# Local attention in a six-layer decoder: TensorE's products of a step put in another order, and exp written to SBUF

## The chip, the cores and the metric

The kernel runs on one core of one Trainium2 chip. The metric is the device time of one execution in microseconds (us). All numbers below are for one core.

## What is computed

32 sequences of 128 tokens with 128 channels pass a decoder: a causal self-attention with 16 small heads, a cross-attention, and then six layers of local attention and a gated MLP. The time goes mostly into the local attention of the six layers (16 heads of 64, window 32):

```python
def attn_layer(x, Wqkv, qs, ksc, Wo):
    q, k, v = split(x @ Wqkv)                     # 16 heads of 64
    q = l2norm(q) * qs;  k = l2norm(k) * ksc
    q = q * cos * scale + rotate_half(q) * sin * scale
    k = k * cos / scale + rotate_half(k) * sin / scale
    sim = einsum('bhwie,bhwje->bhwij', bq, bk2) * 8.0
    sim = where(mask, -finfo.max, sim)            # a band of 32 keys back
    out = einsum('bhwij,bhwje->bhwie', softmax(sim, -1), bv2)
    return out @ Wo

for i in range(6):
    x = attn_layer(shift_tokens(x), ...) + x
    x = ffn_layer(shift_tokens(x), ...) + x
```

## The kernel before

All activations stay in SBUF for the whole run. One *group* is four heads of one sequence, so a sequence has four groups and a layer 128. One *step* of the local attention (`win_step`, `windowed`) takes in a new group and works on up to eight older ones at once, each at another stage; the class `WIN` holds how many steps behind each stage lies. A layer has 128 steps and nine more that drain (`WIN_DRAIN`); the last two of these also start the MLP. Each engine has its own `win_step`, a list of calls in the order of its queue, and they meet at semaphores (`c_...`) alone. So the order of the calls is the order of the work.

For one group:

- TensorE projects q and k (`win_project`, three products of 512 columns into `proj_ps`) and v (`win_values`, three of 256). Weights and input are split in a high and a low part of type fp32r. All these products are recorded on line 653.
- VectorE multiplies by cosines (`win_cos`, L1301) and sines (`win_sin`, L1309). GpSimd adds the two (`win_rotate`, L1051, tile `rotated`). ScalarE squares the projection (`win_square`, L937), VectorE reduces that to norms (`win_norms`, L1317 and L1322), GpSimd raises the norms of two groups at once to the power −1/2 (`win_rnorm`, L1059, odd steps) and scales two groups with it (`win_unit`, L1071, even steps).
- Three steps on, TensorE transposes the result (`win_heads`, L646) and ScalarE copies it to `qk_t` (L928).
- Five steps on, `win_scores` writes the band mask into a PSUM bank, as a product of a bf16 identity with the bf16 mask of 512 columns (L688), and adds 16 products of a 64 by 64 tile of the array (L696: 8 with 64 and 8 with 96 columns, recorded as pairs). VectorE takes the maximum (`win_max`, L1329).
- Six steps on, ScalarE takes exp of the bank, in place in PSUM, in four calls of 128 columns that also give the sums (`win_exponentials`, L946). VectorE takes the reciprocal (L1336), multiplies the bank by it and writes `prob` in SBUF (`win_scale`, L1341). TensorE transposes `prob` (`win_turn_probs`, L707), ScalarE copies that (L963).
- Seven steps on, TensorE multiplies values (`win_sum_values`, L722, a 128 by 32 tile of the array), ScalarE copies (L957), and eight steps on comes the product with `wo_sb` (`win_project_out`, L744).
- Once in four steps the next input is transposed (`win_turn_next`, L629 and L630, `tok` by a product with the identity and a shift), copied (`win_copy_next`, L917) and split (`win_split_next`, L1282), and the finished sequence is added to `y` (`win_add`, L1348).

The scores of a group wait until the bank, used two groups before, is free:

```python
if has(it * STEPS + j - WIN.scores - 2):
    pe.wait_ge(c_scaled, m - 1)
```

In the first phase, before the layers, `add_direct` (L1258) adds `head_out` to `x`, both in SBUF, and `divide` (L1205) multiplies a PSUM bank by `rsum`; GpSimd computes `kz_parts` (L1041) beside them.

Of the kernel before, what the change touches and what calls it, by code (L numbers as in the profile page):

```python
# [15 lines left out]
BF16 = mybir.dt.bfloat16  # L16
# [5 lines left out]
P = 128  # L22
# [51 lines left out]
WIN_DRAIN = 9  # L74
# [71 lines left out]
def build(nc, x_in, ctx_in, a_w, a_m, b_wq, b_bq, b_wk, b_bk, b_wv, b_bv, b_wo, b_bo, wqkv, q_scale, k_scale,  # L146
          wo, ln_g, ln_b, w1, b1, w2, b2, const_d, out):
    with ExitStack() as stack:
# [14 lines left out]
        masks_b = sb("masks_b", [P, 2, P], BF16)  # L163
# [337 lines left out]
        def _(pe):  # L501
# [82 lines left out]
            def scores(phase, it, j):  # L584
                if here(it, j, LAG.scores):
                    g = phase * GROUPS + it * STEPS + j - LAG.scores
                    jl = (j - LAG.scores) % STEPS

                    pe.wait_ge(s_kz_ready, g + 1)
                    if phase == A:  # L590
                        nc.tensor.matmul(score_ps[jl % 2][:, :].rearrange("q (h k) -> q h k", h=HG), ident_b[:, :],
                                         masks_b[:, 0, :].unsqueeze(1).to_broadcast([P, HG, P]), start=True, stop=False,
                                         skip_group_check=True)
                    nc.tensor.matmul(score_ps[jl % 2][:, :], qk_parts[jl % 2][:, 0, :],
                                     kz_parts[jl % 2][:, :, :].rearrange("d h k -> d (h k)"),
                                     start=(phase == B), stop=False, skip_group_check=True).then_inc(s_scores, 1)
# [80 lines left out]

            def win_scores(layer, it, j):
                if here(it, j, WIN.scores):
                    m = layer * GROUPS + it * STEPS + j - WIN.scores  # L680
                    jl = (j - WIN.scores) % STEPS
                    e = jl % 2
                    if e == 0:
                        pe.wait_ge(c_qk, m + 2)
                    if has(it * STEPS + j - WIN.scores - 2):

                        pe.wait_ge(c_scaled, m - 1)
                    nc.tensor.matmul(score_ps[e][:, :].rearrange("q (h k) -> q h k", h=HG), ident_b[:, :],  # L688
                                     masks_b[:, 1, :].unsqueeze(1).to_broadcast([P, HG, P]), start=True, stop=False,
                                     skip_group_check=True)  # L690
                    rows = slice(e * DH, (e + 1) * DH)
                    for jj in range(HG):
                        src = qk_t[(jl - e) % 4 + jj // 2]
                        for lower, keys in ((0, slice(0, DH)), (DH, slice(WINDOW, P))):
                            q0, k0 = (jj % 2) * P + lower, (2 + jj % 2) * P
                            last = nc.tensor.matmul(score_ps[e][lower:lower + DH, jj * P + keys.start:jj * P + keys.stop], src[rows, q0:q0 + DH],  # L696
                                                    src[rows, k0 + keys.start:k0 + keys.stop], start=False, stop=False,
                                                    skip_group_check=True, tile_position=(e * DH, lower))
                    last.then_inc(c_scores, 1)
# [53 lines left out]
            def win_step(layer, it, j):  # L753
                win_project(layer, it, j)
                win_values(layer, it, j)
                win_sum_values(layer, it, j)
                win_heads(layer, it, j)
                win_scores(layer, it, j)
                win_turn_probs(layer, it, j)
                win_project_out(layer, it, j)  # L760
                win_turn_next(layer, it, j)

# [80 lines left out]
        def _(act):  # L843
# [95 lines left out]
            def win_exponentials(layer, it, j):  # L939
                if here(it, j, WIN.exp):  # L940
                    m = layer * GROUPS + it * STEPS + j - WIN.exp
                    jl = (j - WIN.exp) % STEPS
                    act.wait_ge(c_top, m + 1)
                    for h in range(HG):
                        at = score_ps[jl % 2][:, h * P:(h + 1) * P]
                        last = nc.scalar.activation(at, at, ACT.Exp, bias=top[jl % 2][:, h:h + 1], accum_out=psum_raw[jl % 2][:, h:h + 1])  # L946
# [18 lines left out]
            def win_step(layer, it, j):  # L965
                win_exponentials(layer, it, j)
                win_square(layer, it, j)
                win_copy_values(layer, it, j)
                win_copy_heads(layer, it, j)
                win_copy_probs(layer, it, j)  # L970
                win_copy_next(layer, it, j)
# [164 lines left out]
        def _(dve):  # L1136
            dve.wait_ge(s_const_in, 16)
            nc.vector.tensor_copy(ident_b[:, :], ident)
            nc.vector.tensor_copy(masks_b[:, 0, :], const("causal"))
            nc.vector.tensor_copy(masks_b[:, 1, :], const("band")).then_inc(s_cast_done, 1)  # L1140
# [147 lines left out]
            def win_split_next(layer, it, j):  # L1288
                if j % NG == 0 and here(it, j, 4) and here(it, j, -NG):
                    b = it * 2 + j // NG + 1  # L1290
                    win_split(layer, b, (j // NG + 1) % 2)
# [39 lines left out]
            def win_scale(layer, it, j):  # L1331
                if here(it, j, WIN.scale):
# [5 lines left out]
                    if has(it * STEPS + j - WIN.scale - 2):  # L1338

                        dve.wait_ge(c_pturn, m - 1)  # L1340
                    nc.vector.tensor_tensor(prob[jl % 2][:, :, :], score_ps[jl % 2][:, :].rearrange("q (h k) -> q h k", h=HG),  # L1341
                                            rsum[jl % 2][:, :].unsqueeze(2).to_broadcast([P, HG, P]), ALU.mult).then_inc(c_scaled, 1)

            def win_add(layer, it, j):
                if j % NG == 0 and here(it, j, WIN.out + NG):
                    b = it * 2 + (j - WIN.out - NG) // NG
# [3 lines left out]
            def win_step(layer, it, j):  # L1350
                win_cos(layer, it, j)
                win_sin(layer, it, j)
                win_split_next(layer, it, j)
                win_add(layer, it, j)
# [3 lines left out]
                win_max(layer, it, j)  # L1358

# [127 lines left out]
```

## Time and profile before

| | |
|---|---|
| median of 3 runs | 4872.94 us (4870.26 to 4893.98) |
| the profiled execution | 4869.8 us |
| its span | 4867.9 us |
| mean granted clock of TensorE, share of full speed | 0.972 |
| busy over the span: TensorE, its weight loads, VectorE, ScalarE, GpSimd | 94%, 75%, 80%, 75%, 69% |

The span is what the profiler recorded; the execution's time holds 1.9 us more around it. A timeline row gives the start of an instruction from the span's beginning, its duration, engine, line and tiles; "x16" is a merged run of 16. Matmuls overlap, so the distance between two starts tells what TensorE spends on one, not its duration.

### The profile page before, as it was taken

To read this page: it belongs to the slowest core of one execution; us is meant where nothing else is said; L and a number is where in the kernel's file an instruction comes from. 1 tells how busy PE (TensorE), PEld (TensorE's weight loads), DVE (VectorE), ACT (ScalarE), POOL (GpSimd) and SP (SyncE) were. 2 spreads that over 40 slices of the span, in tenths; PEclk is the share of its full clock that TensorE was granted. 3 is DMA by queue.
4 is the path that set the end of the run, shared out by engine and by line. 5 is a ranking of instruction groups with operands and counts; after the bars stand their busy time and mean duration, and the time that the engine had idled before them with its cause. 6 is when DMAs were issued, how large, how long until landed. Compare 5 with 4: busy or idle time off the path is not lost.

```text
span 4867.9 us, 138187 instructions
## 1 busy us (share of the span) xinstructions
PE 4566.6 (94%) x47712; PEld 3649.3 (75%) x47712; DVE 3885.9 (80%) x10444; ACT 3637.3 (75%) x11719; POOL 3378.7 (69%) x2451
## 2 busy tenths in 40 slices
PE   7999996999988999989999889999799998899997
PEld 7988885777766777767777667777577776677776
DVE  7998887888867888778888778887688887788886
ACT  6877884888856888748888558888388886588884
POOL 4443336888847888658888568888488886688882
PEclk9999997999999999989999999999899999999999
DMA  2000000000000000000000000000000000000000
GB/s 72 0 0 0 0 0 14 1 0 0 0 6 19 0 0 0 3 20 1 0 0 0 6 19 0 0 0 1 23 1 0 0 0 6 6 1 0 0 0 18
DMA packets 31372, 26.55 MB, mean 5 GB/s; under 512 B 10308, under 2 KB 23490, under 8 KB 31170
## 3 DMA queue, kind: packets, MB, share of 16 engines
q1 hardware_dynamic: 31170, 23.96, 1.7%
q8 instruction: 114, 1.87, 0.2%
q14 instruction: 88, 0.72, 0.0%
HBM read 21.85 MB, written 2.10 MB: 5 GB/s over the span
## 4 chain that ended last, share of the span: by engine, by line
PE 68%; DVE 17%; issue 9%; POOL 2%; ACT 1%; DVEq 1%; SPq 0%; ACTq 0%; DMA 0%; POOLq 0%
PE bank L653 15%; PE bank L696 9%; PE bank L707 9%; PE bank L646 7%; PE bank L744 7%; PE bank L722 7%; PE bank L809 4%; DVE by_sin L1309 3%; DVE prob L1341 3%; PE bank L688 2%; PE bank L823 2%; DVE qk_parts L1223 2%; DVE by_sin L1216 1%; PE bank L629 1%; DVE qk_t L1395 1%
## 5 line engine op out<-in xcount | busy, mean ns | idle before, releaser
L1051 POOL TENSOR_TENSOR rotated<-by_cos,by_sin 128x512 f32<-128x512 f32 x768 | 977.2, 1272 | 551.8 <-DVE by_sin L1309 412.5
L1059 POOL TENSOR_TENSOR rnorm<-norm2g,neg_half 128x16 f32<-128x16 f32 x384 | 1115.3, 2904 | 126.9 <-DVE norm2g L1322 126.9
L946 ACT ACTIVATE bank<-bank,top 128x128 f32<-128x128 f32 x3072 | 1044.5, 340 | 111.0 <-DVE top L1329 96.8
L1301 DVE TENSOR_TENSOR by_cos<-bank,rot_cos 128x512 f32<-128x512 f32 x768 | 531.1, 692 | 477.0 <-PE bank L653 477.0
L1071 POOL TENSOR_TENSOR rotated<-rotated,rnorm 128x512 f32<-128x512 f32 x768 | 787.3, 1049 | 0.5
L696 PEld LDWEIGHTS bank<-qk_t 64*64 64x64 f32 x12288 | 529.0, 133 | 242.5 <-issue 242.5
L937 ACT ACTIVATE squares<-bank 128x512 f32<-128x512 f32 x768 | 458.6, 597 | 313.1 <-DVE by_sin L1309 301.5
L696 PE MATMUL bank<-qk_t 64*64 64x64 f32 (+1 forms) x12288 | 674.0, 237 | 0.0
L946 ACT ACTIVATION_READ_ACCUMULATOR bank<-bank,top 128x1 f32 x3072 | 629.0, 205 | 0.0
L653 PE MATMUL bank<-wqkv_high,xt_high 128*128 128x512 f32 (+1 forms) x1536 | 598.9, 390 | 17.8 <-ACT vout L957 17.8
L963 ACT ACTIVATE prob_t<-bank 128x512 f32<-128x512 f32 x768 | 458.7, 597 | 200.5 <-PE bank L707 200.5
L1309 DVE TENSOR_TENSOR by_sin<-bank,rot_sin 128x256 f32<-128x256 f32 x1536 | 572.7, 415 | 0.0
L1341 DVE TENSOR_TENSOR prob<-bank,rsum 128x512 f32<-128x512 f32 x768 | 531.0, 691 | 41.1
L707 PE MATMUL bank<-cst,prob 128*128 128x128 f32 x3072 | 504.8, 287 | 46.8 <-DVE prob L1341 36.9
L1317 DVE TENSOR_REDUCE norm<-squares 128x8 f32<-128x512 f32 x768 | 518.8, 676 | 22.7 <-ACT squares L937 22.7
L653 PE MATMUL bank<-wqkv_low,xt_high 128*128 128x512 f32 (+1 forms) x1536 | 528.8, 344 | 0.0
L1329 DVE TENSOR_REDUCE top<-bank 128x4 f32<-128x512 f32 x768 | 525.2, 684 | 3.3 <-issue 1.4
L653 PE MATMUL bank<-wqkv_high,xt_low 128*128 128x512 f32 (+1 forms) x1536 | 525.8, 342 | 0.0
L646 PE MATMUL bank<-cst,rotated 128*128 128x128 f32 x3072 | 508.0, 288 | 18.2 <-POOL rotated L1071 18.2
L1041 POOL TENSOR_TENSOR kz_parts<-qk_parts,cst 128x512 fp32r<-128x512 f32 x256 | 266.1, 1039 | 363.1 <-DVE qk_parts L1223 363.1
L722 PE MATMUL bank<-prob_t,vout 128*32 128x128 f32 x12288 | 496.3, 279 | 13.5 <-ACT prob_t L963 13.5
L744 PE MATMUL bank<-wo_sb,vout 128*128 128x128 f32 x3072 | 473.3, 277 | 0.0
(143 smaller groups left out, 9280.7 us busy)
## 6 DMA issues: line engine op xcount, KB each, us to landing
wqkv_sb<-in_L_ffn_Wqkv_dram SPq DMA_DIRECT2D x36, 256.0 KB, 4.0
wo_sb<-in_L_ffn_Wo_dram SPq DMA_DIRECT2D x48, 64.0 KB, 1.9
out_dram<-y SPq DMA_DIRECT2D x8, 256.0 KB, 3.5
w_sb<-in_L_ffn_W_dram SPq DMA_DIRECT2D x6, 341.0 KB, 3.1
w_sb<-in_L_ffn_W_dram SPq DMA_DIRECT2D x12, 64.0 KB
cst<-in_constants_dram SPq DMA_DIRECT2D x1, 518.0 KB, 3.4
b_sb<-in_L_ffn_b_dram SPq DMA_DIRECT2D x1, 384.0 KB
w_sb<-in_L_ffn_W_dram SPq DMA_DIRECT2D x6, 42.5 KB
```

The costliest lines, as they stand in the source:

```text
L646: last = nc.tensor.transpose(heads_ps[:, k * P:(k + 1) * P], flat[:, k * P:(k + 1) * P], ident)
L653: last = nc.tensor.matmul(dst, a[slot][:, :], w[:, which, cols], start=(n == 0), stop=(n == 2))
L696: last = nc.tensor.matmul(score_ps[e][lower:lower + DH, jj * P + keys.start:jj * P + keys.stop], src[rows, q0:q0 + DH], src[rows, k0 + key ...
L707: last = nc.tensor.transpose(turn_c_ps[:, h * P:(h + 1) * P], prob[jl % 2][:, h, :], ident)
L722: last = nc.tensor.matmul(value_ps[PAD * jj:PAD * (jj + 1), half * P:(half + 1) * P], vout[jl - e + jj // 2][:, at:at + PAD], prob_t[jl % ...
L744: last = nc.tensor.matmul(acc_ps[:, 0:P], vout[(j - 1) % STEPS][:, half * P:(half + 1) * P], wo_sb[:, k * P:(k + 1) * P], start=(k == 0), ...
L946: last = nc.scalar.activation(at, at, ACT.Exp, bias=top[jl % 2][:, h:h + 1], accum_out=psum_raw[jl % 2][:, h:h + 1])
L1051: nc.gpsimd.tensor_tensor(rotated[j % 4][:, :, :, :], by_cos[j % 2][:, :, :, :], by_sin[j % 2][:, :, :, :], ALU.add).then_inc(c_rot, 1)
L1059: nc.gpsimd.tensor_tensor(rnorm[slot][:, :, :].rearrange("t g n -> t (g n)"), norm2g[slot][:, :, :].rearrange("t g n -> t (g n)"), neg_hal ...
L1071: nc.gpsimd.tensor_tensor(at, at, rnorm[slot][:, i, :].unsqueeze(2).to_broadcast([P, 2 * HG, DH]), ALU.mult).then_inc(c_unit, 1)
L1309: last = nc.vector.tensor_tensor(by_sin[j % 2][:, a, :, :].rearrange("t h (s d) -> t h s d", s=2), got[:, a], sines[:, a], ALU.mult)
L1341: nc.vector.tensor_tensor(prob[jl % 2][:, :, :], score_ps[jl % 2][:, :].rearrange("q (h k) -> q h k", h=HG), rsum[jl % 2][:, :].unsqueeze( ...
```

## The change

In TensorE's step the mask becomes a call of its own (`win_mask`), of type fp32r like the projections, and stands right behind them; then come all other products, and the two sets of transposes last. The scores' bank is now free when exp has been taken. exp writes to `prob` in SBUF, and so ScalarE now waits until `prob` was transposed; VectorE multiplies `prob` in place. In ScalarE's step the copy of the next input moves ahead of the copies of heads and probabilities. In VectorE's step the split of the next input and the sum into `y` move from behind the sines to the end of the step, and into the step before. The drain has eight steps.

```diff
-WIN_DRAIN = 9
+WIN_DRAIN = 8
...
-        masks_b = sb("masks_b", [P, 2, P], BF16)
+        causal_b = sb("causal_b", [P, P], BF16)
+        ident_r = sb("ident_r", [P, P], F32R)
+        band_r = sb("band_r", [P, P], F32R)
...
+            def win_mask(layer, it, j):
+                if here(it, j, WIN.scores):
+                    m = layer * GROUPS + it * STEPS + j - WIN.scores
+                    if (j - WIN.scores) % 2 == 0:
+                        pe.wait_ge(c_qk, m + 2)
+                    if has(it * STEPS + j - WIN.scores - 2):
+
+                        pe.wait_ge(c_exp, m - 1)
+                    nc.tensor.matmul(score_ps[(j - WIN.scores) % 2][:, :].rearrange("q (h k) -> q h k", h=HG), ident_r[:, :],
+                                     band_r[:, :].unsqueeze(1).to_broadcast([P, HG, P]), start=True, stop=False,
+                                     skip_group_check=True)
+
             def win_scores(layer, it, j):
...
-                    if e == 0:
-                        pe.wait_ge(c_qk, m + 2)
-                    if has(it * STEPS + j - WIN.scores - 2):
-
-                        pe.wait_ge(c_scaled, m - 1)
-                    nc.tensor.matmul(score_ps[e][:, :].rearrange("q (h k) -> q h k", h=HG), ident_b[:, :],
-                                     masks_b[:, 1, :].unsqueeze(1).to_broadcast([P, HG, P]), start=True, stop=False,
-                                     skip_group_check=True)
...
                 win_project(layer, it, j)
                 win_values(layer, it, j)
+                win_mask(layer, it, j)
+                win_scores(layer, it, j)
                 win_sum_values(layer, it, j)
-                win_heads(layer, it, j)
-                win_scores(layer, it, j)
-                win_turn_probs(layer, it, j)
                 win_project_out(layer, it, j)
                 win_turn_next(layer, it, j)
+                win_heads(layer, it, j)
+                win_turn_probs(layer, it, j)
...
                     act.wait_ge(c_top, m + 1)
+                    if has(it * STEPS + j - WIN.exp - 2):
+
+                        act.wait_ge(c_pturn, m - 1)
...
-                        last = nc.scalar.activation(at, at, ACT.Exp, bias=top[jl % 2][:, h:h + 1], accum_out=psum_raw[jl % 2][:, h:h + 1])
+                        last = nc.scalar.activation(prob[jl % 2][:, h, :], at, ACT.Exp, bias=top[jl % 2][:, h:h + 1], accum_out=psum_raw[jl % 2][:, h:h + 1])
...
                 win_copy_values(layer, it, j)
+                win_copy_next(layer, it, j)
                 win_copy_heads(layer, it, j)
                 win_copy_probs(layer, it, j)
-                win_copy_next(layer, it, j)
...
             def win_split_next(layer, it, j):
-                if j % NG == 0 and here(it, j, 4) and here(it, j, -NG):
-                    b = it * 2 + j // NG + 1
-                    win_split(layer, b, (j // NG + 1) % 2)
+                if j % NG == 3 and here(it, j, -2 * NG + 3):
+                    win_split(layer, it * 2 + j // NG + 2, j // NG)
...
-                    if has(it * STEPS + j - WIN.scale - 2):
-
-                        dve.wait_ge(c_pturn, m - 1)
-                    nc.vector.tensor_tensor(prob[jl % 2][:, :, :], score_ps[jl % 2][:, :].rearrange("q (h k) -> q h k", h=HG),
+                    nc.vector.tensor_tensor(prob[jl % 2][:, :, :], prob[jl % 2][:, :, :],
                                             rsum[jl % 2][:, :].unsqueeze(2).to_broadcast([P, HG, P]), ALU.mult).then_inc(c_scaled, 1)
...
             def win_add(layer, it, j):
-                if j % NG == 0 and here(it, j, WIN.out + NG):
-                    b = it * 2 + (j - WIN.out - NG) // NG
+                if j % NG == 3 and here(it, j, WIN.out + NG - 1):
+                    b = it * 2 + (j - WIN.out - NG + 1) // NG
...
                 win_cos(layer, it, j)
                 win_sin(layer, it, j)
-                win_split_next(layer, it, j)
-                win_add(layer, it, j)
                 win_scale(layer, it, j)
                 win_norms(layer, it, j)
                 win_tok_next(layer, it, j)
                 win_max(layer, it, j)
+                win_split_next(layer, it, j)
+                win_add(layer, it, j)
```

TensorE's queue in one step of the loop of a layer, before. It begins at the last product of a v projection; "32x128 x8" are the values, "64x64" and "64x96" the scores. The last row is the next step's first projection.

```order
L653 MATMUL bank<-wqkv_high,xt_low 128x256
L722 MATMUL bank<-prob_t,vout 32x128 x8
L646 MATMUL bank<-cst,rotated 128x128 x4
L688 MATMUL bank<-masks_b,ident_b 128x512
L696 MATMUL bank<-qk_t 64x64
L696 MATMUL bank<-qk_t 64x96
...
L707 MATMUL bank<-cst,prob 128x128 x4
L744 MATMUL bank<-wo_sb,vout 128x128 x2
L665 REGISTER_ALU
L653 MATMUL bank<-wqkv_high,xt_high 128x512
```

The same stretch in the changed kernel (its lines lie a few further down):

```order
L655 MATMUL bank<-wqkv_high,xt_low 128x256
L688 MATMUL bank<-band_r,ident_r 128x512
L702 MATMUL bank<-qk_t 64x64
L702 MATMUL bank<-qk_t 64x96
...
L728 MATMUL bank<-prob_t,vout 32x128 x8
L750 MATMUL bank<-wo_sb,vout 128x128 x2
L648 MATMUL bank<-cst,rotated 128x128 x4
L713 MATMUL bank<-cst,prob 128x128 x4
L667 REGISTER_ALU
L655 MATMUL bank<-wqkv_high,xt_high 128x512
```

Mask and scores moved from behind the transposes of the heads to behind the projections, the two sets of transposes now stand together at the end, and the product with `wo_sb` stands between values and transposes.

VectorE's queue in the step behind the transposes of the next input, before:

```order
L1301 TENSOR_TENSOR by_cos<-bank,rot_cos 128x512
L1309 TENSOR_TENSOR by_sin<-bank,rot_sin 128x256 x2
L1281 REGISTER_ALU
L1282 TENSOR_TENSOR xt_low<-bank,xt_high 128x128
L1348 TENSOR_TENSOR y<-y,bank 128x128
L1336 RECIPROCAL rsum<-psum_raw 128x4
L1341 TENSOR_TENSOR prob<-bank,rsum 128x512
```

And in the changed kernel, from the maximum of the step before it:

```order
L1339 TENSOR_REDUCE top<-bank 128x4
L1292 REGISTER_ALU
L1293 TENSOR_TENSOR xt_low<-bank,xt_high 128x128
L1355 TENSOR_TENSOR y<-y,bank 128x128
L1309 REGISTER_ALU
L1311 TENSOR_TENSOR by_cos<-bank,rot_cos 128x512
L1319 TENSOR_TENSOR by_sin<-bank,rot_sin 128x256 x2
L1346 RECIPROCAL rsum<-psum_raw 128x4
L1348 TENSOR_TENSOR prob<-prob,rsum 128x512
```

Split and sum stand ahead of the cosines, and the normalisation (L1341, now L1348) reads `prob` where it read a bank.

## Rows read from the trace of the kernel before

**Rows 1.** The page's chain of waits by engine, share of the span.
```profile
PE 68%; DVE 17%; issue 9%; POOL 2%; ACT 1%; DVEq 1%; SPq 0%; ACTq 0%; DMA 0%; POOLq 0%
```

**Rows 2.** By window, attention of layer two: length, busy PE, PEld, DVE, ACT, POOL; clock.
```profile
1500.00:1600.00 100.00, 99.20 (x1167) 76.64 (x1166) 82.36 (x198) 83.70 (x279) 84.36 (x58) 1.00 0.01 1
```

**Rows 3.** Timeline of TensorE, one step: start us, duration us, engine, line, tiles.
```profile
1508.72 0.48 PE L653 MATMUL bank<-wqkv_high,xt_high 128*128 128x512 f32 x1
...
1509.26 0.40 PE L653 MATMUL bank<-wqkv_high,xt_low 128*128 128x512 f32 x1
1509.50 0.28 PE L653 MATMUL bank<-wqkv_high,xt_high 128*128 128x256 f32 x1
...
1509.73 0.28 PE L653 MATMUL bank<-wqkv_high,xt_low 128*128 128x256 f32 x1
1509.94 0.65 PE L722 MATMUL bank<-prob_t,vout 128*32 128x128 f32 x16
1510.52 0.66 PE L646 MATMUL bank<-cst,rotated 128*128 128x128 f32 x4
1511.01 0.38 PE L688 MATMUL bank<-masks_b,ident_b 128*128 128x512 bf16 x1
1511.32 0.88 PE L696 MATMUL bank<-qk_t 64*64 64x64 f32 x16
1512.13 0.66 PE L707 MATMUL bank<-cst,prob 128*128 128x128 f32 x4
1512.62 0.61 PE L744 MATMUL bank<-wo_sb,vout 128*128 128x128 f32 x4
1512.99 0.48 PE L653 MATMUL bank<-wqkv_high,xt_high 128*128 128x512 f32 x1
```

**Rows 4.** Timeline of TensorE: first projections behind turns, and one step with the turn.
```profile
1557.83 0.50 PE L653 MATMUL bank<-wqkv_high,xt_high 128*128 128x512 f32 x1
...
1574.75 0.61 PE L744 MATMUL bank<-wo_sb,vout 128*128 128x128 f32 x4
1575.29 0.32 PE L629 MATMUL bank<-cst,tok 128*64 128x128 f32 x1
...
1575.66 0.50 PE L653 MATMUL bank<-wqkv_high,xt_high 128*128 128x512 f32 x1
...
1593.58 0.50 PE L653 MATMUL bank<-wqkv_high,xt_high 128*128 128x512 f32 x1
```

**Rows 5.** Timeline of VectorE (DVE) and GpSimd (POOL) in the step of rows 3.
```profile
1508.38 2.06 POOL L1071 TENSOR_TENSOR rotated<-rotated,rnorm 128x512 f32<-128x512 f32 x2
1509.69 0.69 DVE L1301 TENSOR_TENSOR by_cos<-bank,rot_cos 128x512 f32<-128x512 f32 x1 [0.42 <-PE bank L653]
1510.30 0.75 DVE L1309 TENSOR_TENSOR by_sin<-bank,rot_sin 128x256 f32<-128x256 f32 x2
1511.13 1.27 POOL L1051 TENSOR_TENSOR rotated<-by_cos,by_sin 128x512 f32<-128x512 f32 x1 [0.69 <-DVE by_sin L1309]
1511.17 0.69 DVE L1341 TENSOR_TENSOR prob<-bank,rsum 128x512 f32<-128x512 f32 x1
1512.73 2.91 POOL L1059 TENSOR_TENSOR rnorm<-norm2g,neg_half 128x16 f32<-128x16 f32 x1 [0.33 <-DVE norm2g L1322]
```

**Rows 6.** First phase, by line (duration ns min/median/max) and in the timeline.
```profile
L1205 DVE TENSOR_TENSOR head_out<-bank,rsum x256: 190/192/194, 38.2 to 764.1; 128x32 f32<-128x32 f32 x128
L1258 DVE TENSOR_TENSOR x<-x,head_out x128: 181/324/336, 38.9 to 362.0; 128x32 f32 x112, 128x32 f32<-128x32 f32 x16
...
56.10 1.04 POOL L1041 TENSOR_TENSOR kz_parts<-qk_parts,cst 128x512 fp32r<-128x512 f32 x1 [0.58 <-DVE qk_parts L1223]
56.85 0.33 DVE L1258 TENSOR_TENSOR x<-x,head_out 128x32 f32 x1
```

**Rows 7.** Groups of instructions: busy us, mean ns of one, idle before.
```profile
L946 ACT ACTIVATE bank<-bank,top 128x128 f32<-128x128 f32 x3072 | 1044.5, 340 | 111.0 <-DVE top L1329 96.8 <-issue 13.5
L877 ACT ACTIVATE prob<-bank,top 128x128 f32<-128x128 f32 x1024 | 287.4, 362 | 13.6 <-DVE top L1249 12.8
```

More of the change, by code:

```diff
@@ L591, in scores @@
                         nc.tensor.matmul(score_ps[jl % 2][:, :].rearrange("q (h k) -> q h k", h=HG), ident_b[:, :],
-                                         masks_b[:, 0, :].unsqueeze(1).to_broadcast([P, HG, P]), start=True, stop=False,
+                                         causal_b[:, :].unsqueeze(1).to_broadcast([P, HG, P]), start=True, stop=False,
                                          skip_group_check=True)
@@ L1138, in _ @@
             nc.vector.tensor_copy(ident_b[:, :], ident)
-            nc.vector.tensor_copy(masks_b[:, 0, :], const("causal"))
-            nc.vector.tensor_copy(masks_b[:, 1, :], const("band")).then_inc(s_cast_done, 1)
+            nc.vector.tensor_copy(ident_r[:, :], ident)
+            nc.vector.tensor_copy(band_r[:, :], const("band"))
+            nc.vector.tensor_copy(causal_b[:, :], const("causal")).then_inc(s_cast_done, 1)
             dve.wait_ge(s_small_in, 16 * 11)
```

## The prediction

> **What bounds the kernel now.** Read first the chain of waits [rows 1]: 68% of the span is TensorE's and 17% VectorE's. The stretches by window [rows 2] then say where the margin is: inside a layer's attention TensorE is busy 99.2%, at full clock, while VectorE, ScalarE and GpSimd stand at 82 to 84%. So in attention the order of TensorE's queue sets the pace, and three other engines are close behind. One step of that queue [rows 3] runs from one first projection product (1508.72) to the next (1512.99), 4.27 us, and its products follow each other without a wait. Every fourth step also transposes the next input: from wo_sb to the projection 0.91 us in place of 0.37, so 0.54 more [rows 3, 4]. Eight steps take 35.75 us [rows 4], 4.47 a step. Two steps with the turn and six at 4.27 would be 35.24; the other 0.5 us, 0.06 a step, are waits in the step behind each turn, where ScalarE and VectorE are late with the probabilities. There are 6 layers of 128 steps, 768 in all, so 0.01 us a step is 7.7 us of the time.
>
> **The change, part by part.** The sum is made against the profiled execution, 4869.8 us; the median of the three runs, 4872.9, stands 3 us above it.
>
> *Order of TensorE's step.* Nothing is added or taken out, so only what it costs to pass from one kind to the next can change. The array is tiled differently for scores (64 by 64) and values (128 by 32) than for the rest. Passing from the last 256-column projection to the values takes 0.21 us, where such a product is otherwise followed after 0.12 [rows 3]: 0.09 for a change of tiling. The mask with its 512 columns is followed by the scores after 0.31, where the 512-column projection is followed after 0.24: 0.07 to 0.09 again. Before there are four such changes in a step (to values, from values, to scores, from scores); after, three: mask to scores, scores to values, values to wo_sb. That takes away 0.09. The one between the two small tilings does not occur before. Its bounds are 0 and the 0.12 of a change with its slower first product; I take 0.09, the nearest row. By the Trainium skill (TensorEngine Tiling (Array Packing), Key Properties) changing the tiling mode, not just the tile, drains the engine, which would also make it 0.09; with 0 the step would be 0.09 shorter. Each run of four transposes takes 0.49 where four at about 0.11 are 0.44 [rows 3]; the two runs become one, which saves 0.05. The fp32r mask costs 0.40 for 0.38 before [rows 3], at most 0.02, taken as 0.01. Sum: 4.27 − 0.09 − 0.05 + 0.01 = 4.13 or 4.14 (4.04 if the middle change is free).
>
> *Waits.* The mask, 1.05 us into the step, waits for exp of the step before instead of the normalised tile; exp is done before the normalisation starts, 2.45 into its step [rows 5], so nothing. Heads go from 1.80 to about 3.1 us in the step; the unit scaling by GpSimd that they wait for gains that margin, and the copy of the heads is needed only by the next step's mask. The probabilities' transposes are now last: they start at 4.13 − 0.44 = 3.69, where before it was 3.41. So the normalisation gets 0.28 more time, and the 0.06 of waits behind a turn should go, helped by the split, the sum into y and the copy of the next input, which leave the path between the sines and the normalisation. With all of it hidden the step is 4.13 + 0.54/4 = 4.27, which is 0.20 below 4.47. The sum for this part alone is −0.20 × 768 = −154 us.
>
> *exp into SBUF.* An exp from PSUM into SBUF took 362 ns where one inside PSUM took 340 [rows 7]: four are 0.09 at most, and 0 if the engine's issue spacing covers it. ScalarE has the room; I take 0.03. The two extra casts at the start cost under 0.6 us once. The drain step that goes held one sum into y, at most 0.3 us a layer: nothing.
>
> *The normalisation in place.* It was 0.69 us with one input in PSUM and rsum in SBUF [rows 5]. Now both inputs are in SBUF. Two rows of the first phase show what that does beside GpSimd [rows 6]. The division, with one input in PSUM, takes 190 to 194 ns in all 256 cases. The addition of head_out to x has two SBUF inputs and the same 128x32 size; it takes 181 at best, 324 at the median. In the timeline it starts at 56.85, while GpSimd's 128x512 product runs from 56.10, and it ends at 57.18, 0.05 behind that product's end. So it is not slowed in proportion; it is held until GpSimd's instruction ends. Streaming 512 elements instead of 32 takes about 0.50 us more (0.69 − 0.19), so a blocked normalisation ends 0.05 + 0.50 = 0.55 after GpSimd. The Trainium skill (SBUF — State Buffer, Who interferes with whom) says just this: a VectorE instruction with two SBUF inputs contends with a GpSimd one that reads SBUF, and the loser is blocked for the whole instruction. That rule speaks against this change, and the trace agrees.
>
> GpSimd adds cosines and sines (1.27 us) 0.08 after the sines end [rows 5], and the normalisation starts 0.04 after that: it comes second in a step in which GpSimd is free. In the new step: cosines at about 0.90, sines end 2.26, the addition 2.34 to 3.61, normalisation ends 4.16, transposes at 4.21 instead of 3.69: **0.51 lost per blocked step**. Every other step GpSimd is still in its power (2.90 us, 16 elements, hardly any reading), and the normalisation goes first. So I expect about two blocked steps in four: 4 × 4.13 + 0.54 + 2 × 0.51 = 18.08, 4.52 a step, 0.05 above 4.47. × 768: +38 us, 4908. A second count gives a floor. The ring power, addition, two scalings, addition, blocked normalisation, norms, power takes 2.90 + 1.27 + 2.06 + 1.27 + 0.55 + 0.87 (from 1511.86, the end of the normalisation, to 1512.73 [rows 5]) = 8.92 for two steps, 4.46 a step. So even with one blocked step in two TensorE's saving is used up. The time from this forecast runs from 4.49 to 4.58 a step, 4885 to 4955.
>
> **The rivals.**
> *TensorE keeps the pace* (chance 0.25). The block does not bite: GpSimd's reads are let in between, or the normalisation starts first, which needs only 0.05 to 0.15 us of shift. For it: the margin of 0.04 [rows 5]. Against: rows 6, where VectorE lost for the whole instruction. Then 4.27 a step, 4716 us; 4.18 with a free middle change, −0.29 × 768 = −223, 4647.
> *The ring alone* (0.20). One step in two is blocked, hidden in part in the turn step, whose transposes come 0.54 later. Then 4.46, or 4.39 where one in four is blocked (4 × 4.13 + 0.54 + 0.51 = 17.57): 4862 down to 4808. Mostly no change.
> *GpSimd passes ahead of the waiting VectorE* (0.10). In the even step addition and both scalings are queued without a gap (1.27 + 2.06). If the lock goes to GpSimd's next instruction each time, a normalisation that comes 0.1 late waits out up to 2.06 more, on one step in two: 0.5 to 1.0 us a step. At 0.5 over 4.52, 5.02, the time is 4870 + 0.55 × 768 = 5292. It decides as soon as exp ends behind the start of the addition in an even step. Nothing before has VectorE waiting across two instructions.
> *The reorder does not do what it says* (0.05). If the drains belong to each kind and not to the tiling, nothing is saved, the turn's waits stay, and the block hits only where there is slack: 4.47, no change.
>
> **How the numbers follow.** The forecast, slower by the block, has 0.40: it is the only case that uses both what TensorE saves and what rows 6 show. Faster by over 0.5% (24 us, about what a measurement of this kernel can tell) is the first rival and a quarter of the ring: 0.30. Within 0.5%: the rest of the ring and the last rival, 0.20. Slower: the forecast and the GpSimd case, 0.50. Predicted 4908. Since the signs are split, the range reaches down over the first rival, 4650, and up to 5010, which takes in three blocked steps in four (18.59, 4.65, 5008). Left out are the GpSimd case and some of the free middle change. The forecast's own range is 4885 to 4955.
>
> **What would show it.** The normalisation's own row: median still 0.69 but a maximum or mean well above 1 us would show the block; its ends 0.55 behind the ends of GpSimd's addition would show the mechanism; a flat 0.69 in all 768 refutes the forecast. GpSimd's addition should sometimes be longer than 1.27, where the normalisation came first. TensorE should fall from 99% busy in attention to about 95%, its waits put down to the normalisation. In a step without a wait the distance between projections should be 4.13, not 4.27; 4.04 or 4.27 would mean that I sized the tiling changes wrongly. The waits behind the turn should be gone if TensorE keeps the pace.

## The result, and the profile after

| | before | after |
|---|---|---|
| median | 4871.6 us (4 runs, 4868.4 to 4894.0) | 4934.2 us (4 runs, 4932.3 to 4939.0) |
| ratio after / before | | 1.012, 95% interval 1.009 to 1.015 |
| TensorE busy, 1500 to 1600 us | 99.2% [rows 2] | 96.0% |
| mean normalisation | 691 ns | 1166 ns |

The change made the kernel slower by 1.2%, 63 us. Predicted were 4908 us, within 4650 to 5010 (4885 to 4955 for the forecast's own case), and "slower" at a chance of 0.50. Where runs of one kernel lie further apart than usual, the granted clock of TensorE differs too: e1 below took 4749 and 4752 us at 0.970, 4769 and 4781 us at 0.964 and 0.961. Below stand the page's chain by engine, as [rows 1], and the stretch of [rows 2].

```profile
PE 59%; DVE 23%; issue 9%; ACT 6%; POOL 2%; DVEq 1%; SPq 0%; ACTq 0%; DMA 0%; POOLq 0%
```

```profile
1500.00:1600.00 100.00, 96.03 (x1099) 76.38 (x1097) 90.62 (x192) 80.59 (x261) 86.64 (x58) 0.99 0.01 2
```

TensorE's part of the chain fell from 68% to 59%, VectorE's rose from 17% to 23%. Inside attention TensorE now stands still 4% of the time, and VectorE has gone from 82% to 91% busy with the same work. The page's groups (busy us, mean ns of one, idle before) and the view of the normalisation's line (duration ns min/median/max, then who waited for it: us, times) say which instruction grew.

```profile
L1061 POOL TENSOR_TENSOR rotated<-by_cos,by_sin 128x512 f32<-128x512 f32 x768 | 1050.1, 1367 | 172.0 <-DVE by_sin L1319 167.7
L1348 DVE TENSOR_TENSOR prob<-prob,rsum 128x512 f32<-128x512 f32 x768 | 895.9, 1166 | 26.5
```

```profile
L1348 DVE TENSOR_TENSOR prob<-prob,rsum x768: 691/694/1821, 818.8 to 4838.9; 128x512 f32<-128x512 f32 x192
...
  PEld bank L713: 187.8, 396
  PE bank L713: 95.6, 240
```

The median of 694 ns hides what happened; the mean of 1166 and the maximum of 1821 show it. There are two kinds of normalisation, and two steps of the timeline (start, duration) show both, and how they come about.

```profile
2300.73 1.28 POOL L1061 TENSOR_TENSOR rotated<-by_cos,by_sin 128x512 f32<-128x512 f32 x1
2303.44 2.91 POOL L1069 TENSOR_TENSOR rnorm<-norm2g,neg_half 128x16 f32<-128x16 f32 x1 [1.43 <-DVE norm2g L1332]
2306.31 1.66 POOL L1061 TENSOR_TENSOR rotated<-by_cos,by_sin 128x512 f32<-128x512 f32 x1
...
2300.88 1.68 DVE L1348 TENSOR_TENSOR prob<-prob,rsum 128x512 f32<-128x512 f32 x1
...
2306.14 0.69 DVE L1348 TENSOR_TENSOR prob<-prob,rsum 128x512 f32<-128x512 f32 x1
```

GpSimd's addition starts at 2300.73 and ends at 2302.01. The normalisation starts 0.15 us behind it, at 2300.88, and ends at 2302.56, 0.55 behind the addition's end. In the next step GpSimd is still in its power when the normalisation starts at 2306.14, and this one takes 0.69. Now the addition comes second, at 2306.31, and it is the addition that takes 1.66 instead of 1.28. Laid against GpSimd's instructions one by one, 402 of the 768 normalisations are free (about 0.69 us) and 366 blocked (1.3 us and more). 360 of these end 546 to 556 ns behind an addition's end, the other 6 as far behind a scaling's. 372 of the free ones started while a power was running. 216 of these ended less than 0.40 us behind the power's end, sooner than the 0.55 of a held one, so the power did not hold them. What TensorE feels stands in its timeline, at the probabilities' transposes of the blocked step; the heads' start at 2301.71, so that 0.90 us pass between the two, where an unhindered step has 0.44:

```profile
2302.61 0.66 PE L713 MATMUL bank<-cst,prob 128*128 128x128 f32 x4 [0.31 <-DVE prob L1348]
```

### The profile page after: what moved, and what is told of

It reads as the page before. It is cut to its first block, busy times and chain, and to the rows that moved or that the text cites. A ratio compares the mean times of both kernels' runs of the same rounds, so it can differ in the third digit from the quotient of the medians.

```text
span 4930.5 us, 138188 instructions
## 1 busy us (share of the span) xinstructions
PE 4596.8 (93%) x47712; PEld 3723.7 (76%) x47712; DVE 4265.9 (87%) x10445; ACT 3692.4 (75%) x11719; POOL 3439.0 (70%) x2451
## 4 chain that ended last, share of the span: by engine, by line
PE 59%; DVE 23%; issue 9%; ACT 6%; POOL 2%; DVEq 1%; SPq 0%; ACTq 0%; DMA 0%; POOLq 0%
PE bank L655 13%; PE bank L702 8%; DVE prob L1348 8%; PE bank L713 7%; PE bank L750 6%; PE bank L728 6%; PE bank L648 5%; PE bank L816 4%; ACT prob L956 3%; PE bank L688 2%; DVE by_sin L1319 2%; DVE by_cos L1311 2%; DVE qk_parts L1234 2%; DVE qk_t L1402 2%; PE bank L830 2%
## 5 line engine op out<-in xcount | busy, mean ns | idle before, releaser
L956 ACT ACTIVATE prob<-bank,top 128x128 f32<-128x128 f32 x3072 | 1086.0, 369 | 130.9 <-DVE top L1339 112.0
L1061 POOL TENSOR_TENSOR rotated<-by_cos,by_sin 128x512 f32<-128x512 f32 x768 | 1050.1, 1367 | 172.0 <-DVE by_sin L1319 167.7
L1348 DVE TENSOR_TENSOR prob<-prob,rsum 128x512 f32<-128x512 f32 x768 | 895.9, 1166 | 26.5
L702 PE MATMUL bank<-qk_t 64*64 64x96 f32 (+1 forms) x12288 | 674.0, 237 | 0.0
L935 ACT ACTIVATE qk_t<-bank 128x512 f32<-128x512 f32 x768 | 459.2, 598 | 245.8 <-PE bank L648 245.2
L956 ACT ACTIVATION_READ_ACCUMULATOR prob<-bank,top 128x1 f32 x3072 | 639.0, 208 | 0.0
L713 PE MATMUL bank<-cst,prob 128*128 128x128 f32 x3072 | 492.6, 283 | 95.7 <-DVE prob L1348 95.6
L750 PE MATMUL bank<-wo_sb,vout 128*128 128x128 f32 x3072 | 547.1, 301 | 0.0
L750 PEld LDWEIGHTS bank<-wo_sb,vout 128*128 128x128 f32 x3072 | 401.9, 190 | 151.5 <-issue 151.1
```

What stands on the lines that cost most here:

```text
L713: last = nc.tensor.transpose(turn_c_ps[:, h * P:(h + 1) * P], prob[jl % 2][:, h, :], ident)
L750: last = nc.tensor.matmul(acc_ps[:, 0:P], vout[(j - 1) % STEPS][:, half * P:(half + 1) * P], wo_sb[:, k * P:(k + 1) * P], start=(k == 0), ...
L956: last = nc.scalar.activation(prob[jl % 2][:, h, :], at, ACT.Exp, bias=top[jl % 2][:, h:h + 1], accum_out=psum_raw[jl % 2][:, h:h + 1])
L1061: nc.gpsimd.tensor_tensor(rotated[j % 4][:, :, :, :], by_cos[j % 2][:, :, :, :], by_sin[j % 2][:, :, :, :], ALU.add).then_inc(c_rot, 1)
L1348: nc.vector.tensor_tensor(prob[jl % 2][:, :, :], prob[jl % 2][:, :, :], rsum[jl % 2][:, :].unsqueeze(2).to_broadcast([P, HG, P]), ALU.mult ...
```

## The experiments

Theory: the normalisation, now with two inputs in SBUF, collides with GpSimd's addition; that alone turns a gain of the new order into a loss. First rival: the new order delays the engines by itself. Second rival: exp's result in SBUF, or working in place, costs by itself.

### One edit at a time

**e1: the order alone.** exp and the normalisation go back to the bank, the mask waits for the normalised tile as before. All moves of calls stay: TensorE's, and with them those in ScalarE's and VectorE's steps, and the shorter drain.

```diff
- activation(prob[jl % 2][:, h, :], at, ACT.Exp, ...)
+ activation(at, at, ACT.Exp, ...)
- tensor_tensor(prob[jl % 2][:, :, :], prob[jl % 2][:, :, :], rsum ...)
+ tensor_tensor(prob[jl % 2][:, :, :], score_ps[jl % 2] ..., rsum ...)
```

> The new order of the products alone: exp is again written in place into the score bank and the normalisation reads that bank, so it has one input in SBUF beside the sums. Theory (the new normalisation collides with GpSimd's addition, and that alone eats what the order saves): no normalisation above 1 us, the step falls from 4.56 us to the unhindered 4.18 plus a quarter of the 0.53 us of a turn, 4.32, so 4934 - 0.25 x 768 = about 4745 us, 4720 to 4830 if another ring shows. Rival (the new order itself delays the other engines): 4870 us or more, with short normalisations.

Measured: 4760.5 us (4749.3 to 4781.1), ratio 0.979 [0.976, 0.982].

**e2: exp and the normalisation alone**, in the old order of the products: the kernel before, with the other half of the diff.

> The old order of the products, with exp written to SBUF and the normalisation in place there. Theory: the old order has the normalisation begin within 0.1 us of GpSimd's addition, so it is blocked at least as often as in the changed kernel, and VectorE and GpSimd set the pace: 4930 to 5060 us, the normalisation's mean above 1.1 us. Rival (the collision is hidden behind TensorE in the old order, the reorder is what costs): 4850 to 4890 us.

Measured: 5231.9 us, ratio 1.075 [1.073, 1.076]. The normalisation's line in e1 and then in e2, with who waits for it:

```profile
L1348 DVE TENSOR_TENSOR prob<-bank,rsum x768: 691/692/694, 819.2 to 4658.2; 128x512 f32<-128x512 f32 x192
```

```profile
L1341 DVE TENSOR_TENSOR prob<-prob,rsum x768: 691/1392/1781, 819.0 to 5135.5; 128x512 f32<-128x512 f32 x192
...
  PEld bank L707: 485.9, 493
  PE bank L707: 392.9, 481
```

The order alone is 109 us faster than before. The in-place edit alone is 362 us slower, far beyond the 5060 that I gave as its end. In the old order 451 of the 768 are blocked, and TensorE asks for the probabilities right after its scores, so little slack takes up a block: a wait of 1.03 us at the transposes is one such case.

```profile
2303.11 0.66 PE L707 MATMUL bank<-cst,prob 128*128 128x128 f32 x4 [1.03 <-DVE prob L1341]
```

### Is it two inputs in SBUF, and is it GpSimd?

**e3: one input moved to PSUM.** The changed kernel, with the 4 sums of each row written into the score bank that exp has read; the normalisation reads them there, and the mask waits for c_scaled in place of c_exp. exp still goes to SBUF and the product is still in place.

```diff
- nc.vector.reciprocal(rsum[jl % 2][:, :], psum_raw[jl % 2][:, :])
+ nc.vector.reciprocal(score_ps[jl % 2][:, 0:HG], psum_raw[jl % 2][:, :])
```

> The changed kernel, but the reciprocal sums are written into the score bank that exp has read, so exp still goes to SBUF and the normalisation has one input in SBUF and one in PSUM. Theory (two SBUF inputs are what is held): no normalisation above 1 us, time as for the order alone, 4720 to 4830 us. Rival (exp's result in SBUF, or the normalisation's being in place, costs by itself): stays at 4900 to 4950 us.

Measured: 4749.2 us (4748.0 to 4751.9), ratio 0.975 [0.974, 0.977].

**e4: GpSimd second.** The changed kernel with one wait more, nothing moved.

```diff
+ if here(it, j, WIN.scale):
+     pool.wait_ge(c_scaled, layer * GROUPS + it * STEPS + j - WIN.scale + 1)
  nc.gpsimd.tensor_tensor(rotated[j % 4] ..., by_cos ..., by_sin ..., ALU.add)
```

> The changed kernel with one wait more: GpSimd's addition of a step begins only when the normalisation of that step is done. Theory: the two never meet, every normalisation takes 0.69 us and every addition 1.27, and the delayed addition has slack enough: 4740 to 4860 us. Rival (GpSimd has no slack: the wait only moves the block to GpSimd's side): 4900 to 5000 us.

Measured: 4753.6 us (4751.4 to 4753.8), ratio 0.976 [0.974, 0.978]. The line in e3, then in e4:

```profile
L1348 DVE TENSOR_TENSOR prob<-prob,bank x768: 686/687/690, 818.8 to 4656.1; 128x512 f32<-128x512 f32 x192
```

```profile
L1350 DVE TENSOR_TENSOR prob<-prob,rsum x768: 691/692/1376, 820.0 to 4658.5; 128x512 f32<-128x512 f32 x192
...
  POOL rotated L1063: 418.8, 612
  PEld bank L713: 38.7, 48
```

Both rivals fall. Moving only the small operand takes the block away from all 768, and so does keeping the two engines apart, but for 12 that met a scaling. GpSimd waits 419 us in e4 and the kernel is 181 us faster for it: those waits are off the path. This is the price of the collision in the changed kernel: 4934.2 − 4753.6 = 180.7 us.

**e7: exp's move without the collision.** e2 with the wait of e4, in the old order.

> The old order of the products with exp into SBUF, as e2, and GpSimd's addition waiting for the normalisation of its step, as e4: exp's new place by itself, free of the collision. Theory (exp's move costs nothing that is not hidden): TensorE's old step of 4.465 us stands, 4850 to 4900 us. Rival (exp's move or the later addition has a price in the old order): 4930 us or more.

Measured: 4863.4 us (4859.4 to 4899.8), ratio 1.000 [0.997, 1.003]. Within these 0.3%, exp into SBUF costs nothing of its own and brings nothing of its own. With e2 this gives the price of the collision in the old order: 5231.9 − 4863.4 = 369 us over 451 blocks, 0.82 us each. In the new order it is 181 us over 366 blocks, 0.49 each. A blocked normalisation is longer by 0.95 us on the mean in e2 and by 1.00 in the changed kernel; the rest was hidden.

### How long is VectorE held?

**e6: the addition in two.** Nothing else changed.

```diff
+ for a in range(2):
-     nc.gpsimd.tensor_tensor(rotated[j % 4][:, :, :, :], by_cos ..., by_sin ..., ALU.add)
+     last = nc.gpsimd.tensor_tensor(rotated[j % 4][:, a], by_cos[j % 2][:, a], by_sin[j % 2][:, a], ALU.add)
```

> The changed kernel with GpSimd's addition issued as two instructions of half the elements, nothing else. Theory (VectorE is held to the end of the one GpSimd instruction that runs, and no longer): the longest normalisation falls from 1.8 us to about 1.3, still ending 0.55 us behind a GpSimd end, a good half of the loss comes back: 4800 to 4880 us. Rival (VectorE is held for as long as GpSimd has work of this kind before it): normalisations still up to 1.8 us, 4920 us or more.

Measured: 4811.5 us, ratio 0.988 [0.986, 0.989]: 123 of the 181 us are back. 289 are blocked. 283 of them take 1.1 to 1.3 us: all start inside a first half addition and end 545 to 553 ns behind its end, with the second half still to come. So VectorE, waiting, gets in before GpSimd's next instruction. The same stands in 168 blocks of e2 and in 362 of e8 below, where a scaling was queued right behind the addition: all end 545 to 555 ns behind the addition. It is not always so: in 6 cases of e6, one early in each layer, VectorE was held through several. VectorE's and GpSimd's timeline there:

```profile
825.35 3.29 DVE L1350 TENSOR_TENSOR prob<-prob,rsum 128x512 f32<-128x512 f32 x1
...
823.29 1.43 POOL L1062 TENSOR_TENSOR rotated<-by_cos,by_sin 128x256 f32<-128x256 f32 x2
824.67 2.05 POOL L1083 TENSOR_TENSOR rotated<-rotated,rnorm 128x512 f32<-128x512 f32 x2
826.67 1.41 POOL L1062 TENSOR_TENSOR rotated<-by_cos,by_sin 128x256 f32<-128x256 f32 x2
```

It starts at 825.35, inside a scaling; GpSimd works without a gap from 823.29 to 828.08, and it ends 0.56 behind that, at 828.64. Why GpSimd kept its turn there and not elsewhere stays open.

### Is GpSimd's ring the pace?

**e8: a short power.** The prediction had counted the ring power, addition, scalings, addition, blocked normalisation, norms as a floor. I now took it for what sets the 4.56 us step of the changed kernel. The power becomes a multiplication of the same 16 elements; the inverse root is left out of the computation.

```diff
- nc.gpsimd.tensor_tensor(rnorm ..., norm2g ..., neg_half[:, :], ALU.pow)
+ nc.gpsimd.tensor_tensor(rnorm ..., norm2g ..., neg_half[:, :], ALU.mult)
```

> The changed kernel with GpSimd's power of the norms (2.9 us, every second step) replaced by a multiplication of the same 16 elements; so the inverse root is left out of the computation. Theory (the pace of 4.56 us is set by the ring power, addition, scalings, addition, held normalisation, norms): the ring loses about 2.5 us in two steps, TensorE sets the pace in spite of held normalisations, 4745 to 4830 us. Rival (what costs is that TensorE's transposes wait straight for the held normalisation): 4890 to 4935 us.

Measured: 5159.3 us, ratio 1.061 [1.058, 1.065]. The theory falls, and the rival's time too, though what it said of TensorE, that its transposes wait straight for the held normalisation, can stand: with 2.7 us of GpSimd's work gone from every second step, the kernel is 225 us slower than the changed one. Line view, then GpSimd's and VectorE's timeline:

```profile
L1348 DVE TENSOR_TENSOR prob<-prob,rsum x768: 691/1452/1817, 818.5 to 5064.4; 128x512 f32<-128x512 f32 x192
```

```profile
2305.88 1.28 POOL L1061 TENSOR_TENSOR rotated<-by_cos,by_sin 128x512 f32<-128x512 f32 x1 [0.97 <-DVE by_sin L1319]
2308.59 0.22 POOL L1069 TENSOR_TENSOR rnorm<-norm2g,neg_half 128x16 f32<-128x16 f32 x1 [1.43 <-DVE norm2g L1332]
...
2306.28 1.43 DVE L1348 TENSOR_TENSOR prob<-prob,rsum 128x512 f32<-128x512 f32 x1
2307.64 0.67 DVE L1327 TENSOR_REDUCE norm<-squares 128x8 f32<-128x512 f32 x1
...
2308.62 0.68 DVE L1339 TENSOR_REDUCE top<-bank 128x4 f32<-128x512 f32 x1
...
2310.88 0.18 DVE L1346 RECIPROCAL rsum<-psum_raw 128x4 f32<-128x4 f32 x1 [0.32 <-ACT prob L956]
2311.09 1.38 DVE L1348 TENSOR_TENSOR prob<-prob,rsum 128x512 f32<-128x512 f32 x1
```

The long power was a shield. With it, the addition of every second step started late, behind the normalisation. Without it GpSimd is idle and starts each addition as soon as the sines are done, just ahead of the normalisation: 728 of 768 are blocked. 5159.3 − 4753.6 is 406 us, 0.56 for each. The rows also suggest what sets the pace when nearly every step is blocked, a ring of VectorE and ScalarE: normalisation (2306.28), norms, maximum (2308.62), exp on ScalarE, reciprocal (2310.88), normalisation (2311.09), 4.81 us once around. That reading of the rows was not tried in a run of its own. GpSimd's ring is refuted as the pace of the changed kernel: over e6, the changed kernel and e8 the loss grows with the number and length of the blocks.

### The rest of the order's gain

e1, e3 and e4 are bound by TensorE. Their step is regular: three of 4.185 us and one with the turn of 4.698, 4.313 on the mean. Before, a step without a wait took 4.27 and one with the turn 4.81, which leaves some 0.06 of the fall from 4.46 to the waits behind the turn, now gone. Whether TensorE's order or the moves in ScalarE's and VectorE's steps took those waits away, no run tells. One step of e4 in TensorE's timeline, then one of e11 (below):

```profile
2301.27 0.28 PE L655 MATMUL bank<-wqkv_high,xt_low 128*128 128x256 f32 x1
2301.39 0.40 PE L688 MATMUL bank<-band_r,ident_r 128*128 128x512 f32 x1
2301.72 0.88 PE L702 MATMUL bank<-qk_t 64*64 64x64 f32 x16
2302.53 0.64 PE L728 MATMUL bank<-prob_t,vout 128*32 128x128 f32 x16
2303.10 0.71 PE L750 MATMUL bank<-wo_sb,vout 128*128 128x128 f32 x4
2303.65 0.60 PE L648 MATMUL bank<-cst,rotated 128*128 128x128 f32 x4
2304.09 0.60 PE L713 MATMUL bank<-cst,prob 128*128 128x128 f32 x4
2304.44 0.48 PE L655 MATMUL bank<-wqkv_high,xt_high 128*128 128x512 f32 x1
```

```profile
1515.18 0.28 PE L655 MATMUL bank<-wqkv_high,xt_low 128*128 128x256 f32 x1
1515.30 0.60 PE L750 MATMUL bank<-wo_sb,vout 128*128 128x128 f32 x4
1515.66 0.48 PE L688 MATMUL bank<-band_r,ident_r 128*128 128x512 f32 x1
1516.07 0.88 PE L702 MATMUL bank<-qk_t 64*64 64x64 f32 x16
1516.88 0.64 PE L728 MATMUL bank<-prob_t,vout 128*32 128x128 f32 x16
1517.45 0.66 PE L648 MATMUL bank<-cst,rotated 128*128 128x128 f32 x4
1517.94 0.60 PE L713 MATMUL bank<-cst,prob 128*128 128x128 f32 x4
1518.30 0.48 PE L655 MATMUL bank<-wqkv_high,xt_high 128*128 128x512 f32 x1
```

In e4 wo_sb takes 0.55 (2303.10 to 2303.65) where it took 0.37 before [rows 3]: it now stands behind the small tiling of the values and ahead of transposes. Part of the 0.18 goes with what stands before it: ahead of the turn's products wo_sb takes 0.64 in e4, behind the values, and took 0.54 before, behind transposes [rows 4].

**e5** puts both transposes ahead of wo_sb (on e4); **e9** is the same on e3.

> The changed kernel with GpSimd's addition behind the normalisation (as in e4), and TensorE's step in another order: projections, mask, scores, values, transposes of the heads, transposes of the probabilities, output projection, the next sequence's turn. Theory (each passage from a matmul to the transposes and back costs TensorE time, e4's 4.185 us step stands 0.055 above the sum of the pieces for that reason): one passage fewer, 4.13 us or a little under, 4754 - 42 = about 4712 us, 4690 to 4730. Rival (the transposes of the probabilities now come 0.55 us earlier and wait for the normalisation): 4750 us or more, with waits of PE for VectorE at the transposes.

> The order of e5 (both transposes ahead of the output projection) on the kernel of e3 (the reciprocal sums in PSUM, no wait added on GpSimd). In e5 an unhindered step took 4.139 us instead of 4.185, but one step in four lost 0.4 us at the heads' transposes and some 0.05 at the probabilities'. Theory (GpSimd's added wait made the heads late in e5): without it most of that goes, 4.139 x 3/4 + 4.683/4 = 4.275 us a step, 4749 - 0.038 x 768 = about 4720 us, up to 4760. Rival (0.5 us less between GpSimd's scalings and the transposes is too little in any case): 4800 to 4830 us as e5.

Measured: e5 4826.0 us (0.991 [0.989, 0.993]), e9 4830.8 us (0.991 [0.989, 0.993]). A step without a wait did fall, to 4.139 us, but both lost 70 us and more against e4 and e3. The waits of e5 by line, over the span (us, times, longest):

```profile
PEld bank L713 <- DVE prob L1350: 132.5, 221, 1.9
PE bank L713 <- DVE prob L1350: 79.1, 216, 1.7
```

The expectation of e9 had misread the trace: the 0.4 us in one step of four were lost between the heads' transposes and the probabilities', waiting for the normalisation, and GpSimd's added wait had no part in it. e9 waits as e5 does, 133.7 us in 221 waits and 80.4 in 216.

**e11** (on e3) and **e12** (on e4) put wo_sb right behind the value projection, so that the transposes stay as late as in e4; **e13** is e11's order on e1, with exp in the bank again.

```diff
  win_values(layer, it, j)
+ win_project_out(layer, it, j)
  win_mask(layer, it, j)
  win_scores(layer, it, j)
  win_sum_values(layer, it, j)
- win_project_out(layer, it, j)
```

> The kernel of e3 with the output projection right behind the value projection, ahead of the mask: projections, output projection, mask, scores, sums over values, transposes of the heads, of the probabilities. As in e5 one passage between matmuls and transposes goes (unhindered step 4.139 us against 4.185 there), but the transposes stay as far behind the projections as in e3, since only the scores come later, by 0.37 us. Theory (e5 and e9 lost because the transposes came too early after the projections): 4749 - 0.046 x 768 = 4714 us, 4705 to 4735. Rival (scores that come 0.37 us later make the maximum, exp and the normalisation too late for the transposes of the probabilities): 4760 us or more.

> The same order as e11 on the kernel of e4 (both edits of the change kept, GpSimd's addition waits for the normalisation). Theory: the same gain, 4754 - 35 = about 4719 us, 4705 to 4745. Rival (the normalisation comes later with the scores, and GpSimd, which waits for it, makes the heads late): 4760 us or more, more than e11.

> The order of e11 on the kernel of e1: exp in place in the score bank, the normalisation reads the bank, so the second edit of the change is undone and only the order of the products differs from the kernel before. Theory (exp's new place gives nothing of its own): as e11 and e12, 4680 to 4700 us. Rival (the score bank that comes free only after the normalisation, instead of after exp, now makes the next mask wait): 4710 us or more, with waits of PE for VectorE at the mask.

Measured: e11 4687.9 us (4684.2 to 4689.7), ratio 0.963 [0.962, 0.964]; e12 4689.4 us, 0.963 [0.962, 0.964]; e13 4686.3 us (4679.6 to 4714.3), 0.963 [0.959, 0.966]. All three beat both kernels, by 3.7% and 5.0%. The gain of e11 over e3 is 61 us, of e12 over e4 64, more than the 35 us expected. A step without a wait takes 4.131: wo_sb falls from 0.55 to 0.36, but the mask behind it takes 0.08 more (0.41) and the heads' transposes behind the values 0.05 more (0.49). The step with the turn takes 4.500 in place of 4.698; there the turn adds 0.37, its own products, where it adds 0.51 in e4. By the steps the gain is (3 × 0.054 + 0.198) / 4 = 0.090 a step, 69 us. That e13 equals e11 and e12 says again that exp's new place is worth nothing here; the whole gain is in the order of the calls.

## Why the prediction was right, point by point

- **"0.51 lost per blocked step", "two blocked steps in four".** Right in mechanism, place and size. 366 of 768 are blocked, 0.48 of the steps, and they cost 0.49 us each (e4). Two times within it were too early and in part cancel: the addition was put at 2.34 us of the step where [rows 5] give 2.41, as in the changed kernel, and the unhindered transposes at 3.69, where e4 has 3.83. The blocks fall where they were forecast: 354 of the free normalisations started in a power that an addition followed. Blocked normalisations end 0.549 us (median) behind GpSimd's end; 0.55 was worked out from [rows 6]. The 128x32 addition of the first phase, read against its one neighbour on GpSimd, was enough to see this. The Trainium skill (SBUF — State Buffer, Who interferes with whom) says that a VectorE instruction with two SBUF inputs contends with a GpSimd one that reads SBUF, and that the one that issues second is blocked fully. The runs agree for additions and scalings: 366 blocks in the changed kernel, none in e3 with one operand in PSUM, and in e6 a block ended with the first half of the addition in 283 of 289. For the power they do not: it reads its 16 elements from SBUF, and 372 normalisations started inside one unheld.
- **Order of TensorE's step, "4.13 or 4.14".** The mis-sized term. Measured 4.185, and 4.313 with the turn instead of 4.27. The change between the two small tilings costs as much as the one from the scores to the transposes: the scores last 0.81 before the values as they did before the transposes, as the 0.09 had it. Both runs of transposes are shorter (0.44 for 0.49, and 0.36 for 0.49 ahead of the projection), the mask 0.02 longer instead of 0.01. What failed is the count by changes of tiling, for wo_sb above all: I moved it as if its 0.37 came along, and it takes 0.55. Against its 0.18 the transposes gave back 0.19 where 0.05 was counted; the 0.04 left over and the mask's 0.01 are the miss of 0.05. "The sum for this part alone is −154 us" became −109 us in e1 and −120 in e3.
- **"The 0.06 of waits behind a turn should go."** It did, once the block was away: between 2300 and 2700 us the steps of e1, e3 and e4 repeat to within 0.01 us.
- **exp into SBUF, "I take 0.03".** Nothing on the path (e7, e13). exp's mean rose from 340 [rows 7] to 369 ns, four times 0.029 or 0.12 a step, a little above the bound of 0.09.
- **The sum.** 4908 against 4934, 26 us low. The order brought some 35 to 45 us less than counted, and the blocks cost 181 us instead of 196 (0.51 × 768 / 2). The two errors have opposite signs and in part cancel, so some of the nearness is luck. The range, 4650 to 5010, held the first rival as well and says little; the forecast's own 4885 to 4955 held the result.
- **"A second count gives a floor."** The ring exists, but it was not what to look at: shortening it made the kernel slower (e8). The forecast did not rest on it.
- **The rivals.** "TensorE keeps the pace" is what e1, e3 and e4 do at 4749 to 4760 us, and the changed kernel does not. "The ring alone" had one step in two blocked but the block partly hidden, 4862 us or less; the blocks are as many, and they cost nearly the full 0.51 each. "GpSimd passes ahead of the waiting VectorE" did not happen in the changed kernel, where 360 of the 366 had a pause of GpSimd behind the addition; with work queued there it happened in 6 of the 289 blocks of e6, and never in e2 and e8. "The reorder does not do what it says" is refuted by e1.
- **"What would show it."** All came: median 0.69 with a mean above 1 us, additions longer than 1.27 (260 of 768 take over 1.3 us and 174 over 1.4; none did before), TensorE at 96%. Only the step without a wait was 4.185, not 4.13.

## What to carry to other kernels

Where two operands of a VectorE instruction lie in SBUF, look at what GpSimd runs at its start: a median can hide the collision, a mean and a maximum will not. The cure can be small; here one operand of four elements a row in PSUM, or one wait that sends GpSimd second, gave back all of the 181 us. And when products are regrouped by kind, cost a group by both its neighbours: wo_sb between values and transposes took 0.55 us, between two plain products 0.36, and moving that one call was worth another 1.3%.

## What the runs showed of the hardware that was not expected

- Making GpSimd faster made the kernel slower by 225 us (e8): a power of 2.9 us on 16 elements does not hold VectorE, and it kept the addition that does from starting first. In e12 372 normalisations start inside a power, and all end within 0.19 us of its end, many before it.
- Whichever starts first wins, by however little. In e2 an addition 0.04 us ahead blocks the normalisation, and a normalisation 0.03 us ahead of the addition is free. In e8 the smallest leads were 0.006 us for an addition and 0.004 for a normalisation.
- Each way the second of the two ends late: an addition that starts 0.15 to 0.18 us behind the normalisation takes 1.65 to 1.69 us in place of 1.27, and ends 1.13 to 1.15 us behind the normalisation's end.
- The same in-place edit cost 362 us in the old order (e2) and some 174 to 185 in the new (after against e1 and e3). The new order does not avoid the block (366 for 451). It starts the probabilities' transposes 3.83 us into the step for 3.41 before, which fits that less of each block reaches TensorE, 0.49 us for 0.82; no run tried that place by itself.
